# Reciprocal deviations moved from GpSimd to ScalarE, with two reorderings on VectorE, in a fused attention and expert layer

**Profiler page.** One profiled execution on the slowest core, in us unless ns is written; L12 is line 12 of the kernel. 1 busy time (PEld: TensorE's weight loads), 2 busy tenths in 40 slices (PEclk: granted clock), 3 DMA queues, 4 the chain that ended last, 5 costly groups with the idle time before them and its releaser, 6 DMA issues. The chain is left out here.

```text
span 531.2 us, 10006 instructions
## 1 busy us (share of the span) xinstructions
PE 478.9 (90%) x2680; PEld 394.7 (74%) x2680; DVE 445.6 (84%) x1427; ACT 305.5 (58%) x671; POOL 352.0 (66%) x322
## 2 busy tenths in 40 slices
PE   1999989999999998875989899999999999999993
PEld 1788877887788887764767577888888887777772
DVE  6789999999999998865687777888888889988995
ACT  2545544344444443223778676777777777767773
POOL 3433488888888888777517300688888787776773
PEclk9999999999999999995799999999999999999997
DMA  8836989968988811044548876899999999999865
GB/s 263 275 124 183 363 298 328 338 242 298 319 314 314 318 59 43 33 149 153 165 160 310 304 281 242 269 287 295 281 286 281 293 313 322 318 333 314 309 203 166
DMA packets 63816, 134.74 MB, mean 254 GB/s; under 512 B 8208, under 2 KB 22928, under 8 KB 58768
## 3 DMA queue, kind: packets, MB, share of 16 engines
q1 hardware_dynamic: 51984, 116.78, 61.6%
q0 software_dynamic: 11776, 17.32, 13.3%
HBM read 29.82 MB, written 63.09 MB: 175 GB/s over the span
## 5 line engine op out<-in xcount | busy, mean ns | idle before, releaser
L900 POOL DMA_INDIRECT rows_in<-yrow,slots x128 | 126.5, 988 | 49.9 <-issue 32.0
L1443 DVE TENSOR_TENSOR hl<-hf,hh 128x512 fp32r<-128x512 f32 x156 | 110.5, 709 | 9.1 <-ACT hh L863 4.1
L859 ACT ACTIVATE hf<-qp,wst 128x512 f32<-128x512 f32 x104 | 72.1, 693 | 37.9 <-PE qp L501 31.8
L1441 DVE CAST hh<-hf 128x512 fp32r<-128x512 f32 x144 | 67.2, 467 | 17.3 <-ACT hf L859 16.1
L949 POOL DMA_INDIRECT yrow<-rows_out,slots x40 | 41.7, 1042 | 50.8 <-DMA rows_out<-yo 37.4
L760 ACT ACTIVATE yrow<-xres,nb,rs 128x128 f32<-128x128 f32 x64 | 26.4, 482 | 59.8 <-DVE nb L1132 59.8
L965 POOL DMA_INDIRECT xres<-rows_out,slots x32 | 50.4, 1576 | 9.7 <-issue 9.7
L499 PE MATMUL qp<-xT_h,wst 128*128 128x512 f32 x104 | 46.0, 442 | 3.1 <-DVE xT_l L1401 2.0
L859 ACT ACTIVATE hf<-kvp,wst 128x512 f32<-128x512 f32 x52 | 36.0, 693 | 21.0 <-PE kvp L501 15.2
L845 ACT ACTIVATE yo<-gate_wo,wv 128x128 f32<-128x128 f32 x156 | 44.2, 371 | 1.1 <-PE gate_wo L494 1.1
L908 POOL TENSOR_TENSOR rs<-ve,half 128x8 f32<-128x8 f32 x20 | 33.8, 1690 | 15.7 <-DVE ve L1019 15.4
(11 more groups left out here) (221 smaller groups left out, 1379.4 us busy)
## 6 DMA issues: line engine op xcount, KB each, us to landing
wst<-wres SPq DMA_DIRECT2D x39, 1030.5 KB, 5.6
rows_out<-tail SPq DMA_DIRECT2D x28, 1280.0 KB
xg<-rows_in SPq DMA_DIRECT2D x39, 272.0 KB
rows_out<-yo SPq DMA_DIRECT2D x39, 256.0 KB, 3.1
wraw<-in_w_experts SPq DMA_DIRECT2D x8, 512.0 KB, 4.6
out_x<-xres SPq DMA_DIRECT2D x16, 256.0 KB
rows_in<-tail SPq DMA_DIRECT2D x11, 272.0 KB, 3.4
rows_in<-yrow,slots POOLq DMA_INDIRECT x128
```

The lines of the kernel that those rows point to most:

```text
L859: nc.scalar.activation(hf[n % N_H][:], hbank(t, c), ACT.Silu, bias=b_part(wst[t % NBUF], c, 1)).then_inc(s["h_silu"], 1)
L900: nc.gpsimd.indirect_dma_start(rows_in, bass.IndirectOffsetOnAxis(ap=slots[:, f, k, j:j + 1], axis=0), rows_of(f)[:, j, :], None).then_inc ...
L1441: nc.vector.tensor_copy(hh[n % N_H][:], hf[n % N_H][:]).then_inc(s["h_high"], 1)
L1443: nc.vector.tensor_tensor(hl[n % N_H][:], hf[n % N_H][:], hh[n % N_H][:].bitcast(F32), ALU.subtract).then_inc(s["h_low"], 1)
```

**Starting point.**

| what | before |
|---|---|
| median of 3 runs | 533.11 us (530.82 to 533.46) |
| profiled execution: its time, its span | 533.01 us, 531.2 us |
| busy share of the span: PE, DVE, ACT, POOL | 90%, 84%, 58%, 66% |
| 110 to 160 us (first stage), busy of 50 us: PE, DVE, ACT, POOL | 46.42, 46.00, 20.72, 42.18 |
| 240 to 400 us (second stage), busy of 160 us: PE, DVE, ACT, POOL | 149.52, 124.34, 114.97, 85.93 |
| power on GpSimd (`rs<-ve,half`, 128x8), 20 times | 33.8 us, 1690 ns each |
| scatter on GpSimd (`rows_in<-yrow,slots`), 128 times | 126.5 us, 988 ns each |

**Reference program.**

```python
def _layernorm(x, axis=-1, eps=1e-05):
    m = jnp.mean(x, axis=axis, keepdims=True)
    v = jnp.var(x, axis=axis, keepdims=True)
    return (x - m) / jnp.sqrt(v + eps)

# attention, x = hidden states [16, 512, 128], 8 heads of 16
q = x_normal @ Wq.T;  k = x_normal @ Wk.T;  v = x_normal @ Wv.T;  o_gate = x_normal @ Wg.T
q = q * cos + rotate_half(q) * sin          # and k likewise
kv = einsum('bshd,bshe->bhde', k, v)
o = (q @ kv * scale + vsum) / (q . ksum * scale + seq_len) + lepe_conv(v)
x = x + (o * o_gate) @ Wo.T
# experts, y = layernorm(x)
probs = softmax(y @ gate_w.T);  top_v, top_i = top_k(probs, 2)
x = x + sum over the two: top_v * (silu(y @ w1[e] + b1[e]) @ w2[e] + b2[e])
```

**Modification.** Three things change in each step of the first stage. `rs` is computed by ScalarE as exp(-0.5 ln(ve)) in two activations ahead of the rows it scales, with one table of functions loaded at the start that holds both; only the last of the twenty stays on GpSimd as a power. On VectorE, `q_s` goes ahead of the slots (`place`) and of `nb` (`shifts`). In `top_values`, the four searches for the places of the largest logits go ahead of the subtraction that shifts the logits.

```diff
+            nc.scalar.preload_act_table_set("natural_log_exp_and_others")
-            nc.scalar.activation(table_load[:], ones_row[0:1, 0:1], ACT.Exp)
+            nc.scalar.activation(table_load[:], ones_row[0:1, 0:1], ACT.Ln)
...
+            def spreads(i):
+
+                after(act, "ve_ready", i + 3)
+                after(act, "ln_rs", i + 2)
+                nc.scalar.activation(ln_ve[:], ve[:], ACT.Ln).then_inc(s["ln_log"], 1)
+                after(act, "ln_log", i + 3)
+                after(act, "xn_ready", all_of(i + 1))
+                after(act, "yn_ready", i - 3)
+                nc.scalar.activation(rs[i % 2][:], ln_ve[:], ACT.Exp, scale=-0.5).then_inc(s["ln_rs"], 1)
...
+                if has_ln(i - 1) and i > -LEAD:
+                    spreads(i - 1)
                 if on(i, 3):
                     rows_normal(e)
...
+                if i == NB:
+                    spreads(NB)
...
-            def spreads(i, par):
-                after(pool, "ve_ready", i + 3)
-                after(pool, "xn_ready", all_of(i + 1))
-                after(pool, "yn_ready", i - 3)
-                nc.gpsimd.tensor_tensor(rs[par][:], ve[:], half[:], ALU.pow).then_inc(s["ln_rs"], 1)
...
-                if has_ln(i):
-                    spreads(i, par)
-                if on(i, 4) and on(i, 0):
-                    to_experts(f, 1, range(SUB - 1, SUB))
-                if on(i, 4) and not on(i, 0):
+                    if on(i, 4):
+                        to_experts(f, 1, range(SUB - 1, SUB))
+                elif on(i, 4):
                     to_experts(f, 1)
...
-            spreads(NB + 1, (NB + 1) % 2)
+            after(pool, "ve_ready", NB + 4)
+            after(pool, "yn_ready", NB - 2)
+            nc.gpsimd.tensor_tensor(rs[(NB + 1) % 2][:], ve[:], half[:], ALU.pow).then_inc(s["ln_rs"], 1)
...
                 link(last, 5)
+                for j in range(n * SUB):
+                    last = nc.vector.max_index(top_at[:, j, :], top8[:, j, :], lgs[:, j, :])
+                link(last, 6)
                 after(dve, "ex_ready", b)
                 nc.vector.tensor_tensor(lg[:, w], lgs[:, w], top8[:, w, 0:1].to_broadcast([P, n * SUB, E]), ALU.subtract
                                         ).then_inc(s["lg_sub"], n)
-                for j in range(n * SUB):
-                    last = nc.vector.max_index(top_at[:, j, :], top8[:, j, :], lgs[:, j, :])
-                link(last, 6)
...
                     nc.vector.tensor_tensor(q_c[:], qp[:, 0:512], cosT, ALU.mult)
+                    after(dve, "qp_psum", b + 1)
+                    nc.vector.tensor_tensor(q_s[:], qp[:, 512:1024], sinT, ALU.mult).then_inc(s["q_sin"], 1)
                     if on(i, 4):
                         place(i - 4)
                     if has_ln(i - 1):
                         shifts(i)
-                    after(dve, "qp_psum", b + 1)
-                    nc.vector.tensor_tensor(q_s[:], qp[:, 512:1024], sinT, ALU.mult).then_inc(s["q_sin"], 1)
```

More of the change, by code:

```diff
@@ L148, in build @@
         ve = sb("ve", [P, 2 * SUB])
+        ln_ve = sb("ln_ve", [P, 2 * SUB])
         rs = [sb(f"rs{i}", [P, 2 * SUB]) for i in range(2)]
@@ L269, in build @@
             consts_set ends_clear ones_set wsplit w_high w_low bef_set
-            st1_ready st2_ready mv1_ready mv2_ready ve_ready ln_rs nb_ready xn_ready xnT_psum xnTh_ready xnTl_ready
+            st1_ready st2_ready mv1_ready mv2_ready ve_ready ln_log ln_rs nb_ready xn_ready xnT_psum xnTh_ready xnTl_ready
             q_psum qp_psum q_sin q_rot kvp_psum k_sin ktok_ready vtok_ready conv_psum g_psum g_saved
```

**Predicted.** No engine alone bounds the step; a loop through VectorE, ScalarE and TensorE does. At 13.95 us instead of 14.19 us, twelve full steps save 3 us, start and end perhaps 1 us: 529.5 us predicted, range 521 to 538.

**Effect.** Run time went up by 2.6%.

The changed kernel takes 547.18 us (median of four runs, 546.13 to 548.95) beside 533.29 us: a ratio of 1.0264 with a 95% interval of 1.0207 to 1.0322. It is 13.9 us slower, outside the range forecast.

What follows compares the result with a forecast made beforehand.

Steps and rivals of the forecast that it cites:

- the early sine product would set off GpSimd's addition beside the slots and the shift: In each step, `q_s` releases GpSimd's `qrot`, 1.28 us, just when VectorE does the slots and `nb`.
- only the shift would be held: Central case: `qrot` holds only `nb`; the step is 13.95 us, 3 us less over the twelve full steps.
- the case on the other side: Slots' product held by all of `qrot` every step: `nb` ends at 3.6 us, step 14.7 us, kernel 6 us later.
- the sum: Step with only `nb` held: 2.85 us to `nb`'s end, 1.9 to the transposes, 9.2 to the next `q_c`: 13.95 us.
- a longer step would be all that late rows cost: Full steps: a hold of `nb` or the slots' product was counted only as step time, 13.95 or 14.7 us.
- its worst case: Slots' product held by `qrot` in every step, at 14.7 us a step; the kernel ends at 539 us.
- TensorE's saved wait for the sine product returns as a wait for the rows: TensorE's 1.12 us wait a step for `q_s` goes, but returns as a wait for `yrow`, as `nb` follows `q_s`.
- the searches moved ahead of the logits' shift: Logits' shift, 1.29 us, meets less of GpSimd's `ktok` addition behind the searches: some 0.6 us back a step.
- Held by nothing: Case in which `qrot` holds no VectorE operation: the step is 13.6 us, a gain of 7 us in all.
- the stretch from the transposes to the next cosine product: From the transposes to the next `q_c`: 9.78 us before, expected about 9.2 us, limited by TensorE's own work.

**Why the prediction was wrong.**

**The main cause.** In each of the twelve full steps VectorE's slot product `tmp`, which reads two tiles from SBUF, is held by GpSimd's addition of the rotated queries: 1.31 to 1.32 us instead of 0.23 us. The shift `nb` and the normalised rows come late by it, TensorE waits 1.5 to 1.8 us a step for the rows, and in four of the eleven steps between the first and the last full one its granted clock falls to a mean of 0.81 to 0.90. With GpSimd's addition started behind `nb`, and nothing else changed, the kernel took 522.81 us instead of 547.18 us, and the clock stayed at 1.00 in all eleven. Of these 24.4 us some 10.6 us are the clock and 13.8 us the hold itself: with TensorE's wait filled by matmuls whose result nobody uses, the hold still there and the clock at 1.00, it took 536.61 us.

**That the early sine product would set off GpSimd's addition beside the slots and the shift was right, and its likeliest extent was wrong.** I took it that only the shift would be held and the slot product would slip through, for a step of 13.95 us, and put the hold of the slot product into the case on the other side, at 14.7 us a step. It was held every time, and a step at full clock took 14.6 us: the shift's end came 3.31 us behind the start of the queries' cosine product, where the sum had 2.85 us. The failing step is this choice between two cases. The trace of before could have settled it: the logits' shift, another VectorE operation on two SBUF tiles, took 0.97 to 1.32 us beside GpSimd's other addition in each of the twelve steps. A collision that a trace shows as a rule is to be expected as a rule wherever a new order makes it possible. The Trainium skill says it on the page "SBUF — State Buffer", section "Who interferes with whom": a VectorE instruction with two SBUF inputs contends with a GpSimd instruction that reads SBUF, because the second input comes through a shared read interface, and the shared ports are an exclusive lock. By that the hold lasts as long as GpSimd's addition, and the trace agrees: the addition from 124.55 to 125.83 us, the slot product from 124.59 to 125.91 us.

**That a longer step would be all that late rows cost was wrong; this is the larger miss.** The sum had no term for the clock. Even its worst case, 539 us, was the hold alone, and the hold alone was measured near it, at the 536.61 us with TensorE's wait filled. The remaining 10.6 us are in the main the lower clock: with the wait filled the eleven steps alone took 8.8 us less. In the slow steps the granted clock went down to 0.50, and a 128x512 matmul there took 0.63 us instead of 0.40 us. What TensorE had done before: it had waited 1.5 to 1.8 us for the rows in one place of each step. Before the change it waited about as often for the sine product, 1.1 us as a rule, and kept its clock. The length of the wait is not the whole of it: with VectorE's order changed and the power left on GpSimd, waits of up to 1.2 us for the rows were followed by a fall too, and which step falls stays open. The Trainium skill, page "TensorE: Matmul & The Clock Gate", section "A second HAM failure mode: psum-queue depth-cycling", tells of a kernel whose short idle times between groups of matmuls let the clock go back and forth between half and full rate. The runs here agree in kind: no idle time near the four falls was longer than 1.8 us.

**That TensorE's saved wait for the sine product returns as a wait for the rows was right.** 11.2 us in 140 us for the sine product became 14.7 us for the rows. Even without the hold, with GpSimd's addition behind `nb`, 5.8 us stayed. With the sine product behind the slots and `nb`, as it used to be, TensorE's wait for it shrank to 3.1 us in the same stretch: `nb` no longer waits for GpSimd's power and ends 1.7 us behind the start of the cosine product instead of 2.3 us. That kernel was the fastest, at 518.74 us. Moving the sine product forward attacked a wait that the other half of the change had already taken away.

**The gains were there.** I gave the searches moved ahead of the logits' shift 0.6 us a step. The shift fell from 1.29 to 0.17 us, since GpSimd's addition of the keys no longer met it. Not all of that is the searches: with them moved and the power left on GpSimd, the shift took 0.49 to 0.82 us in the steps in which the slot product was free. Held by nothing, the step was forecast at 13.6 us, and it measured 13.5 us with GpSimd's addition behind `nb`. Part of that is luck: the shift's end came at 2.2 us where the sum implies 2.5 us, and the stretch from the transposes to the next cosine product took 9.5 us where it has 9.2 us. The move to ScalarE and the searches alone gave 13.23 us a step.

**What I expected after the result, that the power on GpSimd had kept the slot product free, was only half right.** With the power left on GpSimd and VectorE's order changed, the first full step was held, four went without a hold at full clock, the next one without a hold ran at a clock of 0.89, GpSimd caught up and the holds came back; the kernel took 543.8 us and more.

**What to carry to other kernels.**

Before an operation is moved forward, look at what its end releases on GpSimd, and which VectorE operations with two SBUF operands then stand beside it. Here such operations of 32 and 64 elements a partition lasted as long as GpSimd's, 1.3 us, and the remedy was one wait that starts GpSimd's work a microsecond later. Look for these by an operation of 64 or 32 elements that takes over 1 us in the rows. On a step that TensorE nearly fills, price a longer wait of TensorE twice, once as time and once as clock, and read the clock step by step: the mean over the eleven steps (0.94) hides that a few steps paid for it.

**What the runs showed of the hardware that was not expected.**

- Waits of TensorE of 1.5 to 1.8 us a step, in steps that it otherwise fills, were followed by a lower clock in four of eleven steps; a single wait of 1.76 us in the kernel before was not. Which of several like steps falls, the runs do not explain.
- 72 matmuls with no use, in the place of that wait, kept the clock at 1.00 in those steps and took 10.6 us off the kernel.
- An operation that began before GpSimd's was held as well: in the last full step with the power on GpSimd, the slot product's row starts at 230.13 us and `qrot`'s at 230.34 us, and the product lasts 1.59 us, to the end of `qrot`. Being first by 0.2 us did not help.
- VectorE operations with one SBUF input were not held: five `BATCH_NORM_STATS2` took 1.07 us beside `qrot` in the kernel before, and 1.06 us without it in the changed one.
